# Second image's statistics placed later, and transfers regrouped between the queues of a hybrid attention kernel

## The chip, the cores and the metric

The program runs on one core of one Trainium2 chip. The metric is the device time of one execution in microseconds. Before the change three runs gave 4713.87, 4705.97 and 4712.17 us, so the median is 4712.17. One further execution was profiled: 4709.84 us, of which the span from the first to the last instruction is 4707.9 us.

## The reference

The input is two images of 256 channels and 56 x 56 pixels. Two layers follow each other. Sizes in the quoted code: `IMGS` = 2, `PIX` = 3136, `CHUNK` = 448 pixels, `CPI` = 7 chunks an image, `NCHUNK` = 14.

```
x = x + window_attention(group_norm(x))          # 7x7 window, 8 heads of 32, relative position terms
t = tokens(x)
n = layer_norm(t)
g = global_attention(n)                          # 8 heads of 32 over the 3136 tokens of an image
l = local_attention(n)                           # 4 heads of 64, window of 5 tokens
f = silu([g, l] @ fus_w1 + b) @ fus_w2 + b
u = layer_norm(n + f);  u = layer_norm(u + ffn(u))
t = t + u
t = t + mixture(layer_norm(t))                   # top 2 of 8 experts, gelu
```

## The kernel before

Each engine has a program of its own, written out by hand, and they meet only in semaphores. The program is a row of blocks; at the end of a block all engines wait for each other. SP (SyncE) issues nearly all transfers in the order in which they are written, and a wait in that order holds everything behind it. Five blocks matter here.

**`project_maps`** makes, for each of two images, the maps for window attention. For each image it runs `NG` = 78 groups through six PSUM banks, copied out by ScalarE and VectorE in turn: 16 "n" groups (query map, staged in `nstage`, two halves, stored to `nmap`), 16 "v" groups (value map, `vstage`, four buffers, stored to `vmap`), 14 "c" groups (from `c_start` to `c_end`; the map `cmap` stays in SBUF), 16 "h" and 16 "w" groups (row and column terms, made from `cmap`). SP stores the n and v results as they come, and then the three parts of `caug` (`cmap`, `rowsc`, `colsc`), 24 transfers an image, lines 346 to 357. Only then does its loop come to image 2: one-hot loads for the next block (line 329), two map loads (line 332), and image 2's stores (line 337). The group norm of image 2 is computed during image 1: VectorE takes partial statistics between its v copies, and `aggregate` closes them after the last pair; TensorE averages over groups with two small matmuls at `c_start` and `c_start + 4` (`group_mean`, line 491, and `group_deviation`); VectorE and ScalarE finish with `deviation`, `variance`, `root`, `inverse` and `normalise`.

**`window_attention`** runs 14 strips of 4 tiles and 2 head groups. SP loads the strips (`load_strip`, line 630 for `hcaug`), the residual and later the values; at the start ScalarE's queue loads the values of the first four tiles (`load_values`, line 613, 12 transfers) and the one-hot rows for odd strips (line 172, 8 transfers), ahead of its first Exp (line 748).

**`project_tokens`** makes q, k and v of both attentions, chunk by chunk, in seven turns of two chunks. SP stores nine results a chunk (line 937). Ahead of the last turn SP also loads the first three chunks for local attention (`load_local`, five transfers a chunk: twice q, k, values, mask, lines 844 to 849).

**`attend_locally`** runs 14 chunks of four tiles of 112 tokens. A chunk's inputs have three buffers (`LBUF`). When the output of chunk c is normalised, SP stores it and loads chunk c + 3 into the buffer that it frees.

**`global_attention`** first loads q, k and v of the first pair of heads for both images (`load`, 12 transfers an image, lines 1409 to 1417), fills constants (`kks` on GpSimd, `kvs` on VectorE, lines 1559 to 1561), computes the maxima of the first chunk (`kmps`, line 1484), and then runs the long loop.

Of the kernel before, what the change touches and what calls it, by code (L numbers as in the profile page):

```python
# [6 lines left out]
F16 = mybir.dt.float16  # L7
# [167 lines left out]
def project_maps(nc, io, sc, cmap, rowsc, colsc, naug0, c_stored, r_stored, w_stored, ld_h, ld_s):  # L175

    NVB = 4
    with ExitStack() as ctx:
# [127 lines left out]
        with nc.Block() as block:  # L306
            @block.sync
            def _(sp):
# [13 lines left out]
                for b in range(IMGS):  # L322
# [21 lines left out]
                    aug = lambda g, h, rows: sc["caug"][g * HPG + h, rows, b * PIX:(b + 1) * PIX]  # L344
                    flat = lambda part: part.rearrange("p s t r c -> p (s t r c)")
                    wait_all_evacuated(sp, b * NG + c_end)
                    for g in range(NHG):
                        for h in range(HPG):
                            sp.dma_start(aug(g, h, slice(0, HD)), flat(cmap[h * HD:(h + 1) * HD, g, :, :, :, :])).then_inc(c_stored, 16)
                    for g in range(NHG):  # L350
                        wait_all_evacuated(sp, b * NG + c_end + SROWS * (g + 1))
                        for h in range(HPG):
                            sp.dma_start(aug(g, h, slice(HD, HD + WROWS)), flat(rowsc[h * WROWS:(h + 1) * WROWS, g, :, :, :, :])).then_inc(r_stored, 16)
                    for g in range(NHG):
                        wait_all_evacuated(sp, b * NG + w_start + WW // XG * (g + 1))
                        for h in range(HPG):
                            sp.dma_start(aug(g, h, slice(HD + WROWS, AUG)), flat(colsc[h * WCOLS:(h + 1) * WCOLS, g, :, :, :, :])).then_inc(w_stored, 16)
# [5 lines left out]
            @block.gpsimd  # L363
            def _(g):
                nc.gpsimd.memset(xpad[:, :, :, :], 0.0).then_inc(cleared, 1)
                nc.gpsimd.memset(bdwide, 0.0).then_inc(cleared, 1)
                g.wait_ge(cleared, 2)
                for naug in naug0:
                    nc.gpsimd.memset(naug[AUG // 32 * 32:P, :, :, :], 0.0).then_inc(padded, 1)

            @block.vector
            def _(v):
# [74 lines left out]
                for n in range(IMGS * NG):  # L447
                    b, i = divmod(n, NG)
                    if evac_engine(n) == 1:
# [3 lines left out]
                        if b + 1 < IMGS:  # L453
# [18 lines left out]
            def _(a):  # L472
# [5 lines left out]
                for n in range(IMGS * NG):  # L478
                    b, i = divmod(n, NG)
                    if evac_engine(n) == 0:  # L480
# [3 lines left out]
                        if b + 1 < IMGS and i == c_start + 6:  # L484
# [2205 lines left out]
```

## Time and profile before

| what | value |
|---|---|
| median of three runs | 4712.17 us |
| profiled execution | 4709.84 us |
| its span | 4707.9 us |
| TensorE busy | 4177.4 us (89%) |
| VectorE busy | 3100.2 us (66%) |
| ScalarE busy | 2461.3 us (52%) |
| GpSimd busy | 492.9 us (10%) |
| mean granted clock of TensorE | 0.945 |

The page cuts the span in 40 slices; a digit is the busy share of a slice in tenths:

```
PE   6759899897769999999999999999996888865995
DVE  3237677664977777777777777777772677764333
DMA  3444444266450020200202020110003222215336
```

PE is TensorE, DVE VectorE, DMA the mean of the 16 transfer engines. A slice is 118 us. The first three hold `project_maps` and the start of window attention; slices 10 to 12 hold the end of the token projections, local attention and the start of global attention.

### The profile page before, as it was taken

How to read it: one execution, taken by the hardware profiler on the slowest of the kernel's cores; microseconds unless marked ns; L12 is line 12 of the kernel's file. 1: busy time of each engine (PE TensorE's matmuls, PEld its weight loads, DVE VectorE, ACT ScalarE, POOL GpSimd, SP SyncE). 2: the span in 40 equal slices, each digit the busy share in tenths (PEclk: the TensorE clock that was granted, in tenths of full speed). 3: DMA queues.
4: the chain of work that ended last, by engine and by line, in shares of the span. 5: the costliest groups of instructions: out<-in, count | busy, mean ns of one | idle time of the engine just before them, and what ended most of it. 6: DMA issues, size and time to landing. Idle time of an engine off the chain costs nothing. (4 is left out here: it accounts for less than half of the span.)

```text
span 4707.9 us, 92392 instructions
## 1 busy us (share of the span) xinstructions
PE 4177.4 (89%) x31712; PEld 2404.4 (51%) x31712; DVE 3100.2 (66%) x5586; ACT 2461.3 (52%) x4172; POOL 492.9 (10%) x398
## 2 busy tenths in 40 slices
PE   6759899897769999999999999999996888865995
PEld 4536666565634444444444444455552444434994
DVE  3237677664977777777777777777772677764333
ACT  1116566454425555555555555555553566654662
POOL 1000000000000000000000000000001466632331
PEclk9979999898979999999999999999997999987996
DMA  3444444266450020200202020110003222215336
GB/s 131 130 114 96 96 105 104 96 209 213 144 127 30 31 59 32 59 31 33 59 32 59 31 59 31 44 47 31 32 31 101 77 89 92 78 46 154 118 91 196
DMA packets 290183, 392.81 MB, mean 83 GB/s; under 512 B 84755, under 2 KB 264783, under 8 KB 280946
## 3 DMA queue, kind: packets, MB, share of 16 engines
q1 hardware_dynamic: 264554, 290.09, 23.1%
q10 hardware_dynamic: 13480, 69.22, 3.6%
q0 software_dynamic: 11776, 28.14, 1.7%
q8 instruction: 281, 4.60, 0.4%
q14 instruction: 92, 0.75, 0.1%
HBM read 193.42 MB, written 193.85 MB: 82 GB/s over the span
## 5 line engine op out<-in xcount | busy, mean ns | idle before, releaser
L1546 ACT ACTIVATE kprob<-kscore 128x896 f32<-128x896 f32 x1400 | 1278.2, 917 | 948.2 <-PE kscore L1500 948.2
L1576 DVE TENSOR_REDUCE kpart<-kmps 128x1 f32<-128x448 f32 x2744 | 1581.1, 621 | 254.6 <-PE kmps L1484 248.3
L1510 PE MATMUL kacc<-kprob,kvs 128*64 128x448 f32 x5600 | 1305.7, 543 | 10.0 <-ACT kprob L1546 10.0
L1484 PE MATMUL kmps<-kks,kqs 96*64 96x448 f16 x5488 | 927.4, 359 | 27.2 <-DMA kvs<-scratch_gv 25.9
L1500 PE MATMUL kscore<-kqs,kks 97*64 97x448 f16 x5600 | 775.4, 354 | 14.8 <-DMA kqs<-kmt 7.8
L1484 PEld LDWEIGHTS kmps<-kks,kqs 96*64 96x64 f16 x5488 | 323.3, 109 | 499.9 <-DVE kpart L1576 213.4
L1500 PEld LDWEIGHTS kscore<-kqs,kks 97*64 97x64 f16 x5600 | 328.9, 110 | 452.0 <-issue 321.0
L1510 PEld LDWEIGHTS kacc<-kprob,kvs 128*64 128x64 f32 x5600 | 384.9, 137 | 236.0 <-ACT kprob L1546 103.3
L674 PE MATMUL hscore<-hnaug,hcaug 128*112 128x280 f32 x896 | 250.7, 424 | 64.3 <-DMA hcaug<-scratch_caug 23.6
L1594 DVE COPY kaccs<-kacc 128x448 f32<-128x448 f32 x56 | 35.0, 625 | 304.9 <-PE kacc L1510 304.9
L619 ACT COPY hprobT<-htps 100x448 f32<-100x448 f32 x224 | 117.7, 533 | 206.6 <-PE htps L689 205.4
L674 PEld LDWEIGHTS hscore<-hnaug,hcaug 128*112 128x112 f32 x896 | 154.2, 182 | 128.4 <-issue 65.7
L748 ACT ACTIVATE hprob<-hscore,hnmax 112x280 f32<-112x280 f32 x448 | 216.0, 502 | 0.0
L689 PE MATMUL htps<-hident,hprob 112*100 112x112 f32 (+1 forms) x1344 | 190.8, 269 | 22.5 <-ACT hprobT L619 20.4
L773 DVE TENSOR_REDUCE hnmax<-hscore 112x2 f32<-112x560 f32 x224 | 155.6, 735 | 34.8 <-PE hscore L674 34.8
L689 PEld LDWEIGHTS htps<-hident,hprob 112*100 112x100 f32 (+1 forms) x1344 | 124.7, 127 | 103.7 <-DVE hprob L792 59.4
L1467 POOL DMA_DIRECT2D scratch_grden<-krden x16 | 8.3, 519 | 1603.3 <-DVE krden L1599 1600.4
L2513 DVE COPY exs<-etps 128x1024 f16<-128x1024 f16 x56 | 38.7, 692 | 203.0 <-PE etps L2408 203.0
L2438 PE MATMUL eops<-ew,ehs 128*128 x1344 | 166.8, 277 | 0.0
L2420 PE MATMUL ehps<-exs,ew 128*128 128x256 f16 x1344 | 157.9, 275 | 3.7 <-DVE ew L2524 2.1
L2169 DVE RECIPROCAL mstd<-mstd 128x448 f32<-128x448 f32 x42 | 123.9, 2950 | 56.5 <-ACT mstd L2078 56.5
L1951 PE MATMUL mps<-matt,mwc 128*128 128x448 f16 x672 | 141.5, 369 | 21.7 <-DMA mtiles<-in_tiles_dram 18.4
(267 smaller groups left out, 5137.3 us busy)
## 6 DMA issues: line engine op xcount, KB each, us to landing
scratch_xrows<-kfill ACTq DMA_DIRECT2D x56, 1040.0 KB, 3.9
ext<-scratch_xrows SPq DMA_DIRECT2D x56, 260.0 KB, 3.0
hcaug<-scratch_caug SPq DMA_DIRECT2D x28, 462.0 KB
cy<-scratch_yrows SPq DMA_DIRECT2D x28, 448.0 KB, 11.8
hnaug<-scratch_nmap SPq DMA_DIRECT2D x28, 434.0 KB
hvwin<-scratch_vmap SPq DMA_DIRECT2D x104, 100.0 KB
kqs<-scratch_gq SPq DMA_DIRECT2D x48, 196.0 KB, 5.9
kks<-scratch_gk SPq DMA_DIRECT2D x24, 392.0 KB, 7.5
```

The lines of the kernel that those rows point to most:

```text
L674: last = nc.tensor.matmul(score[0:TILE, h, 0:NKEY], caug[half][g][:, h, x, :], naug[half][g][:, h, :, x * TCOLS:x * TCOLS + WCOLS], start= ...
L689: last = nc.tensor.transpose(bank[0:NK[b], c:c + TILE], prob[:, p, h, K0[b]:K0[b] + NK[b]], ident[0:TILE, 0:TILE])
L748: nc.scalar.activation(prob[:, g, h, :], score[0:TILE, h, 0:NKEY], ACT.Exp, bias=nmax[:, g, h:h + 1], accum_out=psum[:, g, h:h + 1]).then_ ...
L773: nc.vector.tensor_reduce(nmax[:, g, 2 * j:2 * j + 2], score[0:TILE, 2 * j:2 * j + 2, 0:NKEY], AX.X, ALU.max, negate=True).then_inc(maxed, 1)
L1484: last = nc.tensor.matmul(mps[h * QT:(h + 1) * QT, m % NMB, 0:CHUNK], qs[target][0:SPLIT, chunk, h, j * QT:(j + 1) * QT], ks[target][0:SPL ...
L1500: ins = nc.tensor.matmul(score[c:c + QT, kt % 2, h, 0:CHUNK], ks[s][:, h, first_key(kt) + c:first_key(kt) + c + QT], qs[s][:, qc, h, :], s ...
L1510: ins = nc.tensor.matmul(acc[at:at + 2 * HD, 0:CHUNK], vs[s][:, kt, h, :, :].rearrange("p a d -> p (a d)"), prob[:, kt % NPB, h, :], start ...
L1546: nc.scalar.activation(prob[:, kt % NPB, :, :], score[:, kt % 2, :, 0:CHUNK], ACT.Exp, scale=float(HD) ** -0.5).then_inc(expd, 1)
L1576: nc.vector.tensor_reduce(part[:, j, kc:kc + 1], mps[:, m % NMB, 0:CHUNK], AX.X, ALU.max).then_inc(reduced, 1)
L1951: last = nc.tensor.matmul(bank, w[:, wp, k, m * P:(m + 1) * P], data[:, xp, k, :], start=k + part == 0, stop=not more and k == tiles - 1 a ...
L2420: last = nc.tensor.matmul(hps[:, n % 2, j // 2, j % 2 * SLOTS:(j % 2 + 1) * SLOTS], w1[:, wp, bass.ds(e, 1), k * HID + j * P:k * HID + (j ...
L2438: last = nc.tensor.matmul(out, hs[:, n % NH, hp, j, s * P:(s + 1) * P], w2[:, wp, bass.ds(e, 1), j * C:(j + 1) * C].rearrange("p e n -> p ...
```

## The change

In `project_maps` the steps of image 2's group norm come later in image 1's row of groups, and the 24 `caug` stores of each image are issued by GpSimd instead of SP. In `window_attention` all first loads are on SP, in a new order. In `project_tokens` GpSimd issues the first three chunks' local loads, after the second turn's stores, and SP none. In `attend_locally` GpSimd issues the loads of chunk c + 3 and fills the constants of global attention; SP issues the first global loads, one part each ahead of chunks 2 to 9. The tiles and semaphores of global attention are created earlier for it, and local attention's work tiles one level further out.

```diff
             def _(g_):   # project_maps, GpSimd; the same loop is removed from SP
...
+                for b in range(IMGS):
+                    wait_all_evacuated(g_, b * NG + c_end)
+                    for g in range(NHG):
+                        for h in range(HPG):
+                            g_.dma_start(aug(g, h, slice(0, HD)), flat(cmap[h * HD:(h + 1) * HD, g, :, :, :, :])).then_inc(c_stored, 16)
+                    for g in range(NHG):
+                        wait_all_evacuated(g_, b * NG + c_end + SROWS * (g + 1))
+                        for h in range(HPG):
+                            g_.dma_start(aug(g, h, slice(HD, HD + WROWS)), flat(rowsc[h * WROWS:(h + 1) * WROWS, g, :, :, :, :])).then_inc(r_stored, 16)
+                    for g in range(NHG):
+                        wait_all_evacuated(g_, b * NG + w_start + WW // XG * (g + 1))
+                        for h in range(HPG):
+                            g_.dma_start(aug(g, h, slice(HD + WROWS, AUG)), flat(colsc[h * WCOLS:(h + 1) * WCOLS, g, :, :, :, :])).then_inc(w_stored, 16)
...
-                            if i == c_start + 1:
+                            if i == c_start + 9:
                                 deviation(b + 1)
-                            if i == c_start + 5:
+                            if i == c_start + 13:
                                 variance(b + 1)
-                            if i == c_start + 7:
+                            if i == c_end + 1:
                                 inverse(b + 1)
-                            if i == c_end + 1:
+                            if i == c_end + 3:
                                 normalise(b + 1, 0)
-                            if i == c_end + 5:
+                            if i == c_end + 7:
                                 normalise(b + 1, 1)
...
-                        if b + 1 < IMGS and i == c_start + 6:
+                        if b + 1 < IMGS and i == c_end:
                             root(b + 1)
...
-                        if b + 1 < IMGS and i == c_start:
+                        if b + 1 < IMGS and i == c_start + 8:
                             group_mean(b + 1)
-                        if b + 1 < IMGS and i == c_start + 4:
+                        if b + 1 < IMGS and i == c_start + 12:
                             group_deviation(b + 1)
...
                 load_strip(0)
+                load_values(sp, 0)
                 load_res(0)
+                for m in range(1, NV):
+                    load_values(sp, m)
                 load_strip(1)
+                for g in range(NHG):
+                    load_onehots(nc, io, sp, naug[1], g, ld_h[1])
                 load_res(1)
...
-                for m in range(NV):
-                    load_values(a, m)
-                for g in range(NHG):
-                    a.wait_ge(padded[1][g], 1)
-                    load_onehots(nc, io, a, naug[1], g, ld_h[1])
...
+def load_global(sc, sp, qs, ks, vs, loaded, p, s, part):
...
+    if part < 3:
...          two loads of q and one of k
+    else:
...          three loads of v
...
-                sp.dma_start(inputs[4][:, :], io["ident"]).then_inc(l_ld_w, 16)
-                sp.wait_ge(zeroed, 64)
-                for half in range(2):
-                    sp.wait_ge(stored[half], 16 * NSTORE * 2)
-                for c in range(LBUF):
-                    load_local(nc, io, sc, sp, inputs, l_ld, c)
-                body(NI - 1)
+                peeled(sp, NI, body)
...
+                g.wait_ge(l_consts, 3)
+                g.dma_start(inputs[4][:, :], io["ident"]).then_inc(l_ld_w, 16)
+                g.wait_ge(zeroed, 64)
+                for half in range(2):
+                    g.wait_ge(stored[half], 16 * NSTORE * 2)
+                for c in range(LBUF):
+                    load_local(nc, io, sc, g, inputs, l_ld, c)
...
                 for c in range(NCHUNK):
+                    if 2 <= c < 10:
+                        load_global(sc, sp, qs, ks, vs, loaded, 0, (c - 2) // 4, (c - 2) % 4)
                     sp.wait_ge(normed, (c + 1) * TPC)
                     sp.dma_start(chan(sc["lo"])[:, :, c * CHUNK:(c + 1) * CHUNK], o[:, c % 2, :, :]).then_inc(stored[c % 2], 16)
-                    if c + LBUF < NCHUNK:
-                        load_local(nc, io, sc, sp, inputs, ld, c + LBUF)
...
+            @block.gpsimd
+            def _(g):
+                for half in range(2):
+                    g.wait_ge(p_stored[half], 16 * 9 * NI)
+                for s in range(IMGS):
+                    nc.gpsimd.memset(ks[s][SPLIT:SPLIT + 1, :, :], MSCALE).then_inc(k_consts, 1)
...          and three memsets of vs, each waiting for the one before
+                for c in range(NCHUNK - LBUF):
+                    g.wait_ge(normed, (c + 1) * TPC)
+                    load_local(nc, io, sc, g, inputs, ld, c + LBUF)
...
-                for s in range(IMGS):
-                    load(0, s)
-                sp.wait_ge(consts, 2)
+                sp.wait_ge(consts, 9)
```

## Rows read from the trace of the kernel before

**Rows 1.** Windows: start:end, length, busy us (instructions) of PE, PEld, DVE, ACT, POOL; PEclk, DMA share, GB/s.
```profile
164.70:183.70 19.00, 0.98 (x3) 0.18 (x1) 0.00 (x0) 0.00 (x0) 0.00 (x0) 0.65 0.47 123
290.50:308.70 18.20, 0.00 (x0) 0.00 (x0) 6.06 (x3) 0.00 (x0) 6.04 (x3) 0.50 0.89 169
308.70:334.60 25.90, 4.05 (x8) 2.32 (x8) 1.48 (x2) 1.25 (x1) 0.00 (x0) 0.50 0.39 98
1142.00:1164.70 22.70, 0.00 (x0) 0.00 (x0) 0.32 (x1) 0.11 (x1) 0.00 (x0) 0.60 0.83 287
1164.70:1359.00 194.30, 148.47 (x1568) 122.05 (x1568) 180.50 (x280) 93.89 (x281) 0.00 (x0) 0.95 0.44 128
1362.10:1382.30 20.20, 0.00 (x0) 0.02 (x1) 3.32 (x8) 0.00 (x0) 10.56 (x2) 0.50 1.01 213
```

**Rows 2.** Waits of TensorE, 60 to 300 us: total us, times, longest.
```profile
PE gps L524 <- ACT gnstage L256: 18.7, 1, 18.7
PE gps L491 <- DVE gmv L388: 13.3, 1, 13.3
```

**Rows 3.** Timeline of VectorE, last v and c copy per image: start, length, what.
```profile
94.70 0.42 DVE L256 COPY gvstage<-gps 124x256 f32<-124x256 f32 x1 [3.69 <-DMA scratch_vmap<-gvstage]
...
115.48 0.62 DVE L256 COPY gc<-gps 128x448 f32<-128x448 f32 x1 [2.46 <-PE gps L518]
...
236.97 0.42 DVE L256 COPY gvstage<-gps 124x256 f32<-124x256 f32 x1 [4.56 <-DMA scratch_vmap<-gvstage]
...
251.61 0.62 DVE L256 COPY gc<-gps 128x448 f32<-128x448 f32 x1 [2.46 <-PE gps L518]
```

**Rows 4.** Timeline of SP's queue where it turns to image 2.
```profile
153.76 7.91 SPq L172 DMA_DIRECT2D hnaug<-in_onehot_dram  x8
161.77 2.90 SPq L165 DMA_DIRECT2D hnaug<-scratch_nmap  x2
164.77 20.07 SPq L337 DMA_DIRECT2D scratch_nmap<-gnstage  x3
```

**Rows 5.** Timelines of SP, TensorE and ScalarE at the start of window attention.
```profile
292.10 1.38 SPq L630 DMA_DIRECT2D hcaug<-scratch_caug  x2
...
308.77 4.05 PE L674 MATMUL hscore<-hnaug,hcaug 128*112 128x280 f32 x8 [23.61 <-DMA hcaug<-scratch_caug]
...
319.42 13.91 ACTq L172 DMA_DIRECT2D hnaug<-in_onehot_dram  x8
...
334.65 0.49 ACT L748 ACTIVATE hprob<-hscore,hnmax 112x280 f32<-112x280 f32 x1
...
369.68 2.14 PE L674 MATMUL hscore<-hnaug,hcaug 128*112 128x280 f32 x8
```

**Rows 6.** Timelines of SP and VectorE at the end of the token projections.
```profile
1110.89 0.37 SPq L937 DMA_DIRECT2D scratch_gq<-iqk  x1
...
1115.06 0.98 SPq L937 DMA_DIRECT2D scratch_lv<-ivst  x1
...
1141.62 0.69 DVE L1120 SCALAR_TENSOR_TENSOR ivst<-ips,ibvl 112x512 f32<-112x512 f32 x1 [0.62 <-PE ips L1000]
...
1162.95 1.23 SPq L937 DMA_DIRECT2D scratch_lv<-ivst  x1
```

**Rows 7.** Timelines of SP and TensorE in local attention.
```profile
1186.97 0.39 SPq L1195 DMA_DIRECT2D scratch_lo<-lout  x1
...
1204.39 1.05 PE L1210 MATMUL lscore<-lkb,lqb 128*112 128x116 f32 x8
```

**Rows 8.** Lines of GpSimd: count, busy us, mean ns of one; idle before.
```profile
L1926 POOL DMA_INDIRECT scratch_xrows<-mrows,mslot x112 | 119.2, 1064 | 123.2 <-ACT mrows L2103 78.7 <-issue 29.9 <-DVE my L2163 10.0
...
L1454 POOL MEMSET kks<- 1x6272 f16 x2 | 10.6, 5321 | 477.4 <-POOLq L1188 477.4
L1462 POOL DMA_DIRECT2D kden<-scratch_gden x16 | 8.5, 535 | 595.8 <-DMA scratch_gden<-kaccs 595.3
```

**Rows 9.** Lines of VectorE in local attention, one of its five.
```profile
L1281 DVE TENSOR_REDUCE lnmax<-lsm 112x4 f32<-112x464 f32 x56 | 35.6, 636 | 1.9
```

More of the change, by code:

```diff
@@ L343, in _ @@
                                      vstage[:, s % NVB, 0:w, :]).then_inc(vstored[s % NVB], 16)
-                    aug = lambda g, h, rows: sc["caug"][g * HPG + h, rows, b * PIX:(b + 1) * PIX]
-                    flat = lambda part: part.rearrange("p s t r c -> p (s t r c)")
-                    wait_all_evacuated(sp, b * NG + c_end)
-                    for g in range(NHG):
[L348 to L357, printed above, removed]
                 for half in nstored:
@@ L831, in token_projections @@
         inputs = (q, k, val, mask, ident, ones)
+        sm = sb("lsm", [TILE, 2, 2, 2, LKEY])
+        nmax = sb("lnmax", [TILE, 2, LHEADS])
+        bias = sb("lbias", [TILE, 2, LHEADS])
+        prob = sb("lprob", [TILE, 2, LHEADS, LKEY])
+        probT = sb("lprobT", [LKEY, 2, LHEADS, TILE])
+        rden = sb("lrden", [P, CT, TILE])
+        o = sb("lout", [P, 2, CT, CHUNK])
+        work = (sm, nmax, bias, prob, probT, rden, o)
         ld_w, ld, consts = sem("l_ld_w"), [sem(f"l_ld{i}") for i in range(LBUF)], sem("l_consts")
@@ L834, in token_projections @@
         project_tokens(nc, io, sc, inputs, ld_w, ld, consts, stored, zeroed)
-        attend_locally(nc, io, sc, inputs, ld_w, ld, consts, stored, zeroed)
+        qs = [sb(f"kqs{s}", [SPLIT + 1, CPI, 2, CHUNK], F16) for s in range(IMGS)]
+        ks = [sb(f"kks{s}", [SPLIT + 1, 2, PIX], F16) for s in range(IMGS)]
+        vs = [sb(f"kvs{s}", [P, KT, 2, 2, HD]) for s in range(IMGS)]
+        loaded, k_consts = [sem(f"k_loaded{s}") for s in range(IMGS)], sem("k_consts")
+        attend_locally(nc, io, sc, inputs, work, ld_w, ld, consts, stored, zeroed, qs, ks, vs, loaded, k_consts)
+        attend_globally(nc, io, sc, qs, ks, vs, loaded, k_consts)
+def load_global(sc, sp, qs, ks, vs, loaded, p, s, part):
+    toks = slice(s * PIX, (s + 1) * PIX)
+    if part < 3:
+        qp, kp = ((0, 0), (0, 1), (1, 0))[part]
+        rows = slice(part * HD, (part + 1) * HD)
+        for h in range(2):
+            sp.dma_start(qs[s][rows, :, h, :], sc["gq"][qp][bass.ds(p * (2 * HD) + h * HD, HD), toks]
+                         .rearrange("d (c n) -> d c n", n=CHUNK)).then_inc(loaded[s], 16)
+        sp.dma_start(ks[s][rows, :, :], sc["gk"][kp][bass.ds(p * (2 * HD), 2 * HD), toks].rearrange("(h d) n -> d h n", h=2)).then_inc(loaded[s], 16)
+    else:
+        full = (KT - 1) * P
+        for h in range(2):
+            cols = bass.ds(p * (2 * HD) + h * HD, HD)
+            sp.dma_start(vs[s][:, 0:KT - 1, h, 0, :], sc["gv"][s * PIX:s * PIX + full, cols].rearrange("(t p) n -> p t n", p=P)).then_inc(loaded[s], 16)
+        cols = bass.ds(p * (2 * HD), 2 * HD)
+        sp.dma_start(vs[s][P - KLAST:P, KT - 1, :, 0, :], sc["gv"][s * PIX + full:(s + 1) * PIX, cols].rearrange("p (h n) -> p h n", h=2)).then_inc(loaded[s], 16)
 def load_local(nc, io, sc, sp, inputs, ld, c):
@@ L1333, in global_attention @@
         sem = lambda n: ctx.enter_context(nc.semaphore(n))
-        qs = [sb(f"kqs{s}", [SPLIT + 1, CPI, 2, CHUNK], F16) for s in range(IMGS)]
-        ks = [sb(f"kks{s}", [SPLIT + 1, 2, PIX], F16) for s in range(IMGS)]
-        vs = [sb(f"kvs{s}", [P, KT, 2, 2, HD]) for s in range(IMGS)]
         prob = sb("kprob", [P, NPB, 2, CHUNK])
@@ L1348, in global_attention @@
         mps = pb("kmps", [P, NMB, 512])
-        consts = sem("k_consts")
-        loaded = [sem(f"k_loaded{s}") for s in range(IMGS)]
         scored = sem("k_scored")
@@ L1445, in group @@
                         ge(sp, (weighed, (p * IMGS + s + 1) * (CPI * KT) + NPB), tick=tick)
-                        load(p + 1, s)
+                        for part in range(4):
+                            load_global(sc, sp, qs, ks, vs, loaded, p + 1, s, part)
                 pairs(sp, group)
@@ L1452, in _ @@
             def _(g):
-                for s in range(IMGS):
-                    last = nc.gpsimd.memset(ks[s][SPLIT:SPLIT + 1, :, :], MSCALE)
-                last.then_inc(consts, 1)
                 def group(p, s, last):
@@ L1557, in _ @@
             def _(v):
-                for s in range(IMGS):
-                    nc.vector.memset(vs[s][:, 0:KT - 1, :, 1, :], 1.0)
-                    nc.vector.memset(vs[s][P - KLAST:P, KT - 1, :, 1, :], 1.0)
-                    nc.vector.memset(vs[s][0:P - KLAST, KT - 1, :, :, :], 0.0)
                 nc.vector.memset(den[:, :], 1.0).then_inc(dstep, 1)
```

48 lines of the change are left out of this document (17 added, 31 removed).

## The prediction

> **What bounds the kernel now.** I read the page first: its 40 slices show TensorE busy for nine tenths of the span, with dips near slices 1 to 3 and 10 to 12, and these are the stages that the diff touches (those from slice 30 on are not). The chain that ended last is a few per cent long and lies at the end of the program, so it says nothing about them. So I went on by stage: the windows view for stretches in which TensorE stands still, the waits view for what ended each pause, and the timeline by engine for what stood ahead of it in a queue.
>
> The windows [rows 1] show five stretches with almost no matmul: TensorE busy 0.98 of 19.0 us at 164.7, 0 of 18.2 and 4.05 of 25.9 us from 290.5 to 334.6, 0 of 22.7 us at 1142.0, 0 of 20.2 us at 1362.1. The waits [rows 2] add one: 13.3 us for VectorE's statistics of the second image. No compute engine is busy for much over half of any of them. A queue or a transfer holds each, and all engines resume together, so time saved there moves everything behind it. I add such savings up to the end of the program; the long stages between (window attention, projections, global loop) keep their length.
>
> **The change part by part.** Times are those of the profiled execution: 4709.84 us, span 4707.9. It lies 2.3 us under the median 4712.17.
>
> *(a) Statistics of image 2 later.* Before, TensorE stops at the first c group until VectorE has aggregated, and this comes only after the last pair of value groups, whose copies go at the pace of their stores. With the two small matmuls at c_start + 8 and + 12, six c groups can fill the banks while the v copies drain. Image 2 has no such statistics and is the measure: from the start of its last v copy to that of its last c copy are 251.61 - 236.97 = 14.64 us, in image 1 115.48 - 94.70 = 20.78 [rows 3]. I take the difference, 6.1 us. It can't be below 0, as nothing is added, nor above the wait of 13.3 [rows 2]. The normalisation moves by one copy on VectorE; sixteen h groups and w_start to the end still lie between it and the first matmul that needs it. Root and inverse come at c_end, both ahead of it in order. Cost 0; without that cover it would be their own few tenths.
>
> *(b) Map parts on GpSimd's queue.* SP sends 24 caug stores of image 1 in order, each set waiting for its copies, then eight one-hot loads from 153.76, two map loads, and only at 164.77 the first nmap store of image 2 [rows 4], though both copying engines are idle from there on, 0.00 of 19.0 us each [rows 1]. Both staging halves stay full, the six banks fill, and TensorE waits 18.7 us [rows 2]. After the change SP reaches the one-hots as soon as the last value store of image 1 is out (some us after the last v copy at 94.70, [rows 3]) and waits for image 2's first copy with an empty queue. I take 18.7. Below: 0, if the stores stay late for another reason. Above: 19.0, the whole stretch. GpSimd must issue 24 transfers per image. Its nearest rows are 0.52 to 1.06 us for one [rows 8], so 13 to 26 us beside copies that make them ready one set after another. The four after the last column copy take 2 to 4 us before the barrier, as on SP; I charge 1 us.
>
> *(c) Ordered loads for window attention.* The first Exp runs at 334.65 because ScalarE first issues 12 value loads and 8 one-hot loads, until 333.33, although the scores it needs were started at 308.77 [rows 5]. Block start is 290.5, so 44.2 us. After: SP's strip loads are out 3.0 us after the start (293.48); they now lead the queue, with the values behind them and strip 2 last. Landing took 15.3 us in the crowd (308.77 - 293.48); alone, 0.95 MB at the 169 GB/s of that stretch [rows 1] takes 5.6. I take 11, nearer to the crowd's half, as the stores of (b) still drain. Scores and first maximum add 4.05 + 0.74. First Exp at 18.8, gain 25.4; the bounds give 21.0 and 30.8. What is late next: strip 2 and its one-hots, needed 35.0 us after the first Exp [rows 5], so at 54 in the new order. The old crowd had issued everything 42.8 us after the block start, the one-hots last. Cover 11 us; if it is gone, each us late is a us lost, and I charge 1.
>
> *(d) Local loads on GpSimd.* In the last turn SP issues 15 loads ahead of the final stores, so the last store leaves at 1164.18, though its data were ready at 1142.31 [rows 6]. A chunk's eight stores need 5.15 us when nothing is ahead (1110.89 to 1116.04). The block then ends near 1147.5: 16.7 us. Bounds 0 and 21.9 (1164.18 - 1142.31). The loads themselves move to the time after the second turn, beside the projections; I charge 1 us for delayed stores, and at worst they give back all 16.7.
>
> *(e) Local attention's own loads.* A chunk's normalised output leaves at 1186.97 and the chunk three later is first read at 1204.39 [rows 7]: GpSimd has 17.4 us to emit five transfers and land them. Emission: q 2 x 128, k 256, values 464 and mask 112 rows make 1088; 1.064 us for 128 rows [rows 8] gives 9.0 us (2.7 if each transfer costs what a small one does, 5 x 0.535). Landing is between 0 and the 20.2 us of the first global load; I take 5, a quarter of it, as these loads come one chunk at a time. 14 is under 17.4: cost 0. GpSimd's new memsets (2 x 5.3 us for kks, [rows 8], at most as much again for kvs) end before its first load is due, 22 us after the start. Per us above 17.4 the stage would lose 11/3 us: 11 chunks behind three buffers.
>
> *(f) First global loads during local attention.* The 20.2 us stretch at 1362.1 is TensorE waiting for twelve loads, transfer engines at 1.01 [rows 1]. With those in place it needs only its constants: I leave 0.7 us, gain 19.5, bounds 0 and 20.2. Cover: local attention moves data 0.44 of 194.3 us = 86 us; two images of global loads add 2 x 20.4 = 41; 127 of 194 fit. The six memsets leave VectorE's queue, which hid under the same wait: 0.
>
> By the rows the transfers of all five places are held by order, with one weak spot: the share is 0.83 at 1142.0 and 0.89 at 290.5 [rows 1]. The Trainium skill, "DMA: Bandwidth & Descriptors", section "Issuing engines are not separate DMA queues", says that transfers issued by scalar, sync or gpsimd all run on the same 16 engines, and that spreading the issue saves only the sequencer's time. The trace agrees in part: 0.83 and 0.89 leave little room there, 0.47 and 0.39 leave much. By that rule (b) to (d) would give only what the transfer engines had idle; the result is rival 2.
>
> **The sum.** 6.1 + 18.7 + 25.4 + 16.7 + 19.5 = 86.4; less 1 + 1 + 1 for what I charged and 1 for slower transfers, 82. 4709.84 - 82 = 4628 us.
>
> **Rivals.**
> 1. *A new wait in local attention.* The global loads share the engines with the chunk loads, and landing takes the full 20.2 us: 9.0 + 20.2 - 17.4 = 11.8 us late, times 11/3 = 43. Time 4628 + 43 = 4671. For it: the kvs loads have 128-byte rows. Against: the room of 67 us above. Chance 0.10.
> 2. *The transfers are the limit, not their order.* Then (b) saves 19.0 x (1 - 0.47) = 10, (c) 18.2 x 0.11 + 25.9 x 0.61 = 17.8, (d) 22.7 x 0.17 = 3.9, with (a) and (f) as above: 57, so 4653. For it: the 0.83 at 1142.0. Against: the block end there waits for issue, not landing. Chance 0.12. The rule cited above is this one.
> 3. *Slower: GpSimd can't emit beside VectorE.* In local attention VectorE is busy 180.5 of 194.3 us [rows 1]. If it shuts GpSimd out while it runs, emission and landing may need over 17.4 + 82 x 3/11 = 39.8 us a chunk, and from there on the kernel is slower; at four times my emission, 36 + 8, the loss is 97 and the time 4725. Against: GpSimd's 112 scatters [rows 8] ran at 1.06 us each in the stages near slice 32 of the page, where VectorE shows 0.7, and the reduction of 464 elements takes 636 ns [rows 9], 1.4 ns each, an ordinary rate. Chance 0.05. The Trainium skill, "SBUF — State Buffer", section "SBUF: two separate sides", states this trap for VectorE's two-port performance modes, during which GpSimd can't write descriptors. No run here shows it.
> 4. *The change does not do what it says in (b):* SP stays held by another wait ahead of the nmap stores. Then 18.7 is missing: 4647. Its waits there (one-hot padding, image 1's stores) were met long before, so I give it 0.03 and leave the forecast 0.70.
>
> **How the numbers follow.** Predicted 4628. The forecast's own range: all upper bounds, 6.1 + 19.0 + 30.8 + 21.9 + 20.2 = 98, give 4612; 20 us less than my sum gives 4648. To hold 8 in 10 I reach over rivals 2 and 4 to 4656; rivals 1 and 3 stay out (0.15). A measurement of this kernel can tell about 0.2%, 9.4 us. Forecast and rivals 1, 2 and 4 are faster, 0.95, and rival 3 is slower, 0.05; 0.01 of each I put within 0.2%, for several losses together or for rival 3 at its turning point: 0.94, 0.02, 0.04.
>
> **What would show it.** (a) no wait of TensorE for the aggregated statistics at the first c group; (b) nmap stores of image 2 sent within a few us of their copies and no wait for gnstage; (c) first Exp about 19 us after the block start, and scores of strip 2 without a wait for one-hots; (d) first local score about 6 us after the last projection copy; (e) 14 chunks of local attention still in about 194 us; (f) first kmps matmul within 1 us of the block start. The prediction is wrong if the chunks grow longer, if a wait for loads takes the place of the one removed, or if the long stages change length.

## The result: half of the forecast gain

The changed kernel took 4670.2 us (median of four runs, 4664.3 to 4680.0) against 4709.86 us before (4706.0 to 4713.9): ratio 0.9918, 95% interval 0.9898 to 0.9937. It is faster by 40 us (the two profiled executions lie 39 us apart). The forecast was 82 us, 4628 us, with a range of 4612 to 4656; the measured time lies above the range. It lies where rival 1 had put its time (4671), but that is mostly a coincidence, as the traces show.

The way to compare two traces of the same work is to follow one instruction at a time: the start of the same instruction before, less its start after, is by how much the changed kernel is ahead there. The last column is the forecast, summed up to the same point.

| start of | before | after | ahead | forecast |
|---|---|---|---|---|
| last column copy of the maps (VectorE) | 285.20 | 261.12 | 24.1 | 24.8 |
| first memset of window attention (GpSimd) | 290.49 | 272.98 | 17.5 | 23.8 |
| first Exp | 334.65 | 285.16 | 49.5 | 49.2 |
| row-sum reciprocal, first tile of strip 2 | 375.34 | 337.54 | 37.8 | 48.2 |
| token projections, reciprocal of chunk 6 | 997.09 | 959.95 | 37.1 | 48.2 |
| the same of chunk 8 | 1031.75 | 1009.71 | 22.0 | 47.2 |
| first maximum of local attention | 1167.42 | 1129.27 | 38.2 | 63.9 |
| last output of its chunk 0 | 1186.48 | 1152.96 | 33.5 | 62.9 |
| last output of its chunk 13 | 1358.60 | 1338.68 | 19.9 | 62.9 |
| first maximum of global attention | 1383.04 | 1343.16 | 39.9 | 82 |
| last output row | 4703.69 | 4665.05 | 38.6 | 82 |

Read downwards, the five gains are all there, each near its size or above it: 24.1 for the first two together, then 32.0, 16.1 and 20.0 us. Between them the lead falls five times: 6.6 us at the block end, 11.7 at strip 2, 15.1 in one chunk of the projections, 4.6 in the first chunk of local attention and 13.6 in the later ones. The forecast had charged 4 us for all of these.

The windows of the changed kernel, beside [rows 1] (start:end, length, busy us of PE, PEld, DVE, ACT, POOL; granted clock, DMA share, GB/s):

```profile
144.60:154.60 10.00, 10.00 (x25) 4.58 (x25) 2.02 (x3) 1.24 (x3) 0.00 (x0) 1.00 0.54 177
...
261.70:273.00 11.30, 0.00 (x0) 0.00 (x0) 0.00 (x0) 0.02 (x1) 1.99 (x5) 0.56 0.34 89
273.00:282.20 9.20, 0.04 (x1) 0.07 (x1) 6.06 (x3) 1.26 (x1) 6.03 (x3) 0.50 0.61 151
319.40:329.50 10.10, 0.00 (x0) 0.00 (x0) 1.55 (x6) 0.65 (x4) 0.00 (x0) 0.59 0.21 72
930.00:946.00 16.00, 16.00 (x95) 10.13 (x93) 10.26 (x13) 8.53 (x15) 0.00 (x0) 1.00 0.66 200
946.00:958.00 12.00, 12.00 (x80) 8.77 (x79) 7.02 (x10) 5.25 (x9) 11.96 (x15) 1.00 0.99 260
958.00:980.00 22.00, 10.83 (x75) 7.82 (x73) 4.69 (x4) 3.80 (x7) 0.06 (x1) 0.84 0.98 273
980.00:997.00 17.00, 16.35 (x67) 8.39 (x68) 11.60 (x14) 9.67 (x16) 0.00 (x0) 0.80 0.65 204
...
1120.30:1126.50 6.20, 0.00 (x0) 0.00 (x0) 0.00 (x0) 0.06 (x1) 0.00 (x0) 0.74 0.86 293
1126.50:1342.00 215.50, 152.28 (x1568) 125.80 (x1568) 186.32 (x280) 93.75 (x281) 57.73 (x63) 0.91 0.69 147
1342.00:1343.10 1.10, 0.68 (x4) 0.36 (x6) 0.13 (x2) 0.00 (x0) 0.00 (x0) 0.50 0.00 0
...
1177.00:1287.00 110.00, 78.33 (x821) 64.82 (x819) 93.86 (x147) 47.91 (x145) 28.12 (x36) 0.94 0.96 188
```

The first row answers to the 19.0 us of image 2's first map stores: TensorE is busy throughout. The 44.2 us from block start to first Exp are 12.2 now, the 22.7 at the end of the projections are 6.2, the 20.2 at the global start about one. Four stretches are new or longer. TensorE stands still from 261.7 to 273.0 with a block that won't end (some 5 us in the kernel before), and from 319.4 to 329.5 with the transfer engines at 0.21. From 946 on they are at 0.98 to 0.99, and from 958 on TensorE is busy for 10.8 of 22 us. Local attention takes 212.6 us from its first score to its last output, and 215.5 to the end of its block, where the kernel before took 194.3 to its last output; the share is 0.96 in its middle.

What ended these pauses, from the waits view (TensorE's three rows and VectorE's one: total us, times, longest), each from its own stretch:

```profile
PE hscore L680 <- DMA hnaug<-in_onehot_dram: 10.5, 1, 10.5
...
PE ips L1006 <- DMA ixin<-scratch_x: 11.8, 1, 11.8
...
DVE ixl L1132 <- DMA scratch_lv<-ivst: 16.5, 1, 16.5
...
PE lscore L1252 <- DMA lmaskb<-in_lmask_dram: 12.4, 6, 5.7
```

And from the timelines of GpSimd, SyncE's queue and VectorE (start, length, what, idle before):

```profile
262.23 1.97 POOL L370 DMA_DIRECT2D scratch_caug<-gcolsc  x4 [8.78 <-DVE gcolsc L267]
272.98 1.59 POOL L738 MEMSET hcaug<- 64x1792 f32 x1 [8.79 <-POOLq L306]
...
291.27 23.03 SPq L172 DMA_DIRECT2D hnaug<-in_onehot_dram  x8
...
1131.07 5.32 POOL L1231 MEMSET kks<- 1x6272 f16 x1 [173.01 <-DMA scratch_lv<-ivst]
1131.41 5.00 DVE L1326 TENSOR_SCALAR lbias<-lnmax 112x4 f32<-112x4 f32 x1
```

GpSimd has issued its last store at 264.2 and its own queue holds the block until 273.0. SyncE needs 23 us to issue eight one-hot loads. VectorE's tiny bias operation, 0.17 us as a rule, takes 5.00 beside a memset.

### The profile page after: what moved, and what is told of

Read it like the earlier page. It is cut to its first block and busy times, and to the rows that moved or that the text cites. A ratio compares the mean times of both kernels' runs of the same rounds, so it can differ in the third digit from the quotient of the medians.

```text
span 4669.2 us, 92394 instructions
## 1 busy us (share of the span) xinstructions
PE 4184.3 (90%) x31712; PEld 2407.5 (52%) x31712; DVE 3102.8 (66%) x5580; ACT 2459.7 (53%) x4172; POOL 581.5 (12%) x523
## 5 line engine op out<-in xcount | busy, mean ns | idle before, releaser
L749 ACT ACTIVATE hprob<-hscore,hnmax 112x280 f32<-112x280 f32 x448 | 215.7, 501 | 11.7 <-DVE hnmax L774 11.7
L695 PE MATMUL htps<-hident,hprob 112*100 112x112 f32 (+1 forms) x1344 | 191.6, 270 | 22.2 <-ACT hprobT L620 19.9
## 6 DMA issues: line engine op xcount, KB each, us to landing
cy<-scratch_yrows SPq DMA_DIRECT2D x28, 448.0 KB, 12.9
```

The source lines that it names most:

```text
L695: last = nc.tensor.transpose(bank[0:NK[b], c:c + TILE], prob[:, p, h, K0[b]:K0[b] + NK[b]], ident[0:TILE, 0:TILE])
L749: nc.scalar.activation(prob[:, g, h, :], score[0:TILE, h, 0:NKEY], ACT.Exp, bias=nmax[:, g, h:h + 1], accum_out=psum[:, g, h:h + 1]).then_ ...
```

## The experiments

My theory after this comparison: the forecast gains are real, and four places give some back, each by a mechanism of its own (local attention by two, the memset and the loads). The rival in each case: the loss has another cause, or mending it only moves it. Each kernel below is the changed kernel with one edit. The lead at the last column copy differed from run to run, 24.1 to 30.8 us, in all eleven traces that keep the first two parts of the change, and the executions of one kernel lie 8 to 22 us apart; so I read each verdict from the fall of the lead within its own stage, and the total only beside it.

**Column stores of image 2 on SyncE.**

```diff
-  (GpSimd)  for g in range(NHG): wait for its column copies; 4 stores    # image 2
+  (SyncE)   the same 8 stores, after the last vmap store, own semaphore
```

> The changed kernel, with the eight column stores of the second image sent by SyncE instead of GpSimd (own semaphore). Theory: the first block ends 8.8 us after GpSimd's last store leaves (264.2 to 273.0) because GpSimd's closing drain, 9.28 us, waits for its own transfers; SyncE's stores left the block end 0.7 us after the last issue before. So the block ends near 266 and the first Exp comes about 6 us earlier, 4664 us. But what is saved here may be taken back by the second strip's wait for one-hots, 10.5 us at 319 to 329.5, if those loads keep their own length; the block's start then still moves by 6 us and they with it, so I expect it to stay. Rival: the end waits for something else that ends at 272.8 (the stores of the engine before, landing); then the block end stays within 1 us of 273.0 and the time at 4670.

Measured: 4665.8 us. The lead stays at 27.9 from the last column copy to the block's first memset, where it had fallen by 6.6. SyncE's queue:

```profile
247.03 14.90 SPq L348 DMA_DIRECT2D scratch_caug<-gcolsc  x8
262.60 0.75 SPq L646 DMA_DIRECT2D hident<-in_ident_dram  x1
```

The next block starts 0.7 us after SyncE's last store is issued (261.93), against 8.8 us after GpSimd's. So it is GpSimd's end of block, and not the data, that held it.

**One-hot loads on GpSimd.**

```diff
-  (SyncE, after values and strip 1)  load_onehots(..., sp, naug[1], g, ld_h[1])
+  (GpSimd, after its memsets)        g.wait_ge(padded[1][j], 1); load_onehots(..., g, naug[1], j, ld_h[1])
```

> The changed kernel, with the eight one-hot loads of the second window buffer moved from the end of SyncE's first queue to GpSimd, which issues them right after its memsets (about 279 instead of 291 to 314). Theory: of the 50.7 us that the first window step had gained, 12.9 are lost at 319.4 to 329.5 where the scores of strip 2 wait for these loads, since they are last in a long queue. Earlier issue ends the wait: the lead at strip 2 stays near 50, time 4670 - 11 = 4659 us, bounds 4655 to 4663. Rival: these loads are slow in themselves or the transfers together are the limit; then the wait stays at 8 to 12 us or moves into the first loads (first Exp later than 12.2 us after the block start), time 4668 to 4672.

Measured: 4651.9 us, ratio 0.9890 (0.9870 to 0.9911), beyond the better bound. TensorE's wait is gone and the lead doesn't fall at strip 2: 52.9 to 54.1 us. GpSimd's timeline and the landing of the tile's transfers:

```profile
275.66 4.04 POOL L172 DMA_DIRECT2D hnaug<-in_onehot_dram  x8 [0.30 <-POOL hnaug L738]
...
DMA to landing us min/median/max: 3.4/6.4/9.8
```

Eight issues take 4.0 us here and 23.0 on SyncE, and the last lands by 289 (279.2 + 9.8); from SyncE the scores had to wait until 329.5, 38 us after the first issue. From GpSimd's queue the loads are not slow: the rival falls. The stage explains 12.9 of the 18.3 us between the two medians; the rest is not shown to come from this edit. The edit also does two things at once, another queue and an issue 12 us earlier in the block (6.3 us after its start instead of 18.3), and no run separates them. The Trainium skill, "DMA: Bandwidth & Descriptors", section "Why a DMA increments its semaphore by 16 and not by 1", says that a transfer is split over the largest number of engines, up to 16, that divides the slowest dimension of both sides, and names GpSimd's direct copies as a partial exception; these loads have 34 rows, so by that rule two engines serve each on SyncE's queue. The traces agree: the semaphore of the eight loads is updated 24 times in the changed kernel, eight times at the issues and 16 times later, two for each load, and 128 times here, 16 for each. In the changed kernel the first of the 16 comes 20.5 us after the first issue (311.8) and the last 17.7 us later, so more than half of the 38 us had passed before any of these data landed.

**First local loads spread.**

```diff
-  wait for chunks 0 to 3; load_local chunks 0, 1, 2
+  for c in 0, 1, 2: wait for 4 + 2 c chunks; load_local chunk c
```

> The changed kernel, with the fifteen local loads that GpSimd issues during the token projections spread: one chunk's five loads after chunks 4, 6 and 8 instead of all after chunk 4. Theory: the burst fills the transfer engines (share 0.99 from 946 to 980, usual share there 0.64 to 0.67), the stores and the next input wait behind it, and the lead falls from 37.1 to 20.7 us in one turn. Spread, each turn carries 1.34 MB more, some 6 us of all engines in a turn that leaves 6 us idle: the lead stays at 33 to 37, time 4670 - 14 = 4656 us, bounds 4654 to 4662. Rival: it is GpSimd's descriptor work or the order behind the loads, not the sum of the transfers; then each of the three turns loses about 5 us and the time stays at 4668 to 4672.

Measured: 4659.7 us. The lead falls from 43.1 to 39.3 us over the projections, 3.8 instead of 15.1. Windows of the two chunks into which the first two sets fall:

```profile
940.00:957.00 17.00, 17.00 (x104) 11.24 (x103) 11.16 (x13) 8.90 (x15) 4.00 (x5) 1.00 0.97 296
...
974.00:991.00 17.00, 17.00 (x105) 11.21 (x103) 12.08 (x14) 9.18 (x16) 3.99 (x5) 1.00 0.98 295
```

One set lifts the share from 0.66 to 0.97 and TensorE stays busy for all 17 us; three sets at once did not fit. The loss was the sum of the transfers in one chunk, not GpSimd's work.

**Memsets at the global start.**

```diff
-  (local attention, GpSimd)   memset kks row, kvs columns
+  (global attention, GpSimd)  the same; TensorE waits for them ahead of the first scores
```

> The changed kernel, with the eight memsets of the global attention's constants moved from the start of local attention to the start of global attention on the same engine, and TensorE's wait for them put ahead of the first scores instead of ahead of the first maxima. Theory: in the first chunk of local attention VectorE's small scalar operation takes 5.00 us instead of 0.17 while GpSimd's memset of 5.32 us runs, and the lead falls by 4.8 us there (38.15 to 33.3). Without it the lead stays at 38, time 4670 - 4.8 = 4665 us. Rival: the first chunk's loss is the late landing of loads and not the memset, and then nothing changes, 4670; or the memsets now hold the same kind of operation at the global start, and the loss moves there.

Measured: 4660.3 us. The lead no longer falls in the first chunk of local attention (41.9 to 44.2 us instead of 38.2 to 33.5), and the global start still gives 20.2. The bias operation in the changed kernel and in this one, from the view of its tile (ns, min/median/max):

```profile
L1326 DVE TENSOR_SCALAR lbias<-lnmax x56: 170/170/5003, 1129.9 to 1330.7; 112x4 f32<-112x4 f32 x56
```
```profile
L1317 DVE TENSOR_SCALAR lbias<-lnmax x56: 169/170/242, 1126.2 to 1320.6; 112x4 f32<-112x4 f32 x56
```

**Global loads back at the global start.**

```diff
-  (SyncE, local attention)  if 2 <= c < 10: load_global(..., 0, (c - 2) // 4, (c - 2) % 4)
+  (SyncE, global attention) all eight parts first
```

> The changed kernel, with the global attention's first loads moved back from local attention to the start of global attention (the memsets stay where the change put them). Theory: the 13.6 us that local attention loses from its fifth chunk on (lead 33.5 to 19.9) come from sharing the transfer engines with these loads, share 0.98 to 1.05 there against 0.44 before. Without them the chunks run at the old pitch of 13.27 us on GpSimd's loads alone, the lead at the block end is 33 us, and the global start pays its 20.2 us again: 4670 + 6.5 = 4676 us. Rival: GpSimd's queue is late by itself (4.0 us to issue, 5 to 15 us to land); then local attention loses the 13.6 us all the same and the time is 4670 + 20 = 4690 us.

Measured: 4671.5 us. After the memsets' chunk the lead is 39.3 at the end of every chunk to the last: with GpSimd's loads alone local attention loses nothing, and the rival falls. A window of the kernel before, the same of this kernel and, for the price, TensorE's wait at the global start:

```profile
1188.00:1338.00 150.00, 114.69 (x1264) 93.38 (x1262) 145.28 (x228) 74.84 (x227) 0.00 (x0) 1.00 0.54 156
...
1150.00:1300.00 150.00, 114.90 (x1264) 93.61 (x1264) 145.28 (x227) 75.11 (x227) 41.81 (x53) 1.00 0.61 153
```
```profile
PE kmps L1506 <- DMA kvs<-scratch_gv: 26.3, 1, 26.3
```

Part (f) as it was made is thus worth 20.0 less 13.6, some 6 us. The totals, 4671.5 and 4670.2, are too near to show it.

**Local loads back on SyncE, global loads where the change put them.**

```diff
-  (GpSimd)  wait normed; load_local(..., g, inputs, ld, c + LBUF)
+  (SyncE)   wait normed; load_local(..., sp, ...); then the chunk's store
```

> The changed kernel, with the local loads of chunk 3 on moved back to SyncE's queue, ahead of the chunk's store, while the global loads stay on SyncE during local attention. Theory (the transfer engines are shared): local attention loses about the same 13.6 us, within 4 us either way; time 4666 to 4675 us. Rival (GpSimd's queue is the cause): the loss goes, time 4670 - 13 = 4657 us.

Measured: 4682.1 us; the lead falls by 26.8 us from the end of chunk 0 to that of chunk 13 (44.0 to 17.2). Both sides missed: the loss is neither the same nor gone, it doubles. SyncE's queue in this kernel, and what VectorE waited for:

```profile
1205.87 7.44 SPq L883 DMA_DIRECT2D lmaskb<-in_lmask_dram  x1
1213.35 0.85 SPq L1225 DMA_DIRECT2D scratch_lo<-lout  x1
1214.24 7.77 SPq L866 DMA_DIRECT2D kvs<-scratch_gv  x2
1222.05 1.86 SPq L868 DMA_DIRECT2D kvs<-scratch_gv  x1
1223.96 1.70 SPq L878 DMA_DIRECT2D lqb<-scratch_lq  x2
```
```profile
DVE lout L1337 <- DMA scratch_lo<-lout: 19.5, 8, 8.5
```

Single issues of a mask or of values take up to some 7 us there (the row of 7.77 is two issues, 0.9 and 6.8), and the chunk's store and the next local loads stand behind them; VectorE's waits for stores are 19.5 of the 26.8 us. So one queue for both is worse than two, 26.8 us against 13.6, with the local loads ahead of the store; in the kernel before, the store went first, and no run here has that order beside the global loads.

**The two queues exchanged.** Local loads on SyncE, the eight global parts on GpSimd.

> The changed kernel, with the two queues of local attention exchanged: the local loads from chunk 3 on go out on SyncE as in the kernel before, the global attention's first loads on GpSimd, one part after each of chunks 1 to 8. With both on SyncE local attention had lost 26.8 us from its second chunk on, with local loads on GpSimd 13.6, with no global loads none. Theory: transfers of one queue start in order, so local loads behind a global part on SyncE wait for it, and apart from that the engines are shared; with the queues apart again, whichever has which, the loss is near 13.6 (10 to 17) and the time 4668 to 4676 us. Rival: SyncE's queue is the slower way for local loads beside other transfers, or GpSimd serves them first; then the loss stays over 22 us and the time at 4678 or more.

Measured: 4668.0 us; the lead falls from 43.1 to 25.5, 17.5 us, just over the theory's 10 to 17 and well under the rival's 22. TensorE waits for loads for 2.2 us only, VectorE for stores that stand behind them:

```profile
DVE lout L1339 <- DMA scratch_lo<-lout: 13.7, 6, 5.4
```

With separate queues the loss is of a like size whichever has which, but that doesn't show one cause: the share is 0.74 from 1150 to 1256 here, 0.88 in the changed kernel, and VectorE's 13.7 us for stores, which this edit too puts behind the local loads, are most of the loss. That the global loads cost the changed kernel its 13.6 us is shown by moving them back; how much of the loss here is the order of loads and store stays open.

**Fewer loads during local attention.** With the memsets at the global start, and:

```diff
+  (local attention)   q and k of image 1 of the first head pair, after chunks 1, 4 and 7
+  (global attention)  its values, then all of image 2; TensorE waits for q and k, and for the values ahead of the scores
```

> The kernel with the memsets at the global start, and in addition only the nine q and k loads of the first image during local attention (chunks 2, 5 and 8); the first image's values and all of the second image's loads follow at the start of global attention, where the maxima need q and k alone. Theory: three of eight parts, none of them with 128-byte rows, leave the transfer engines room, and the 13.6 us are not lost: 4670 - 4.8 - 12 = 4653 us, bounds 4651 to 4658. Rival: the values are needed before they land at the global start (33 us of maxima, loads of 20 us each image), and up to 10 us come back there; or local attention loses as before, 4665.

Measured: 4649.8 us, ratio 0.9873 (0.9851 to 0.9896). Local attention loses 2.2 us (43.9 at chunk 0's end to 41.7 before the last), the global start gives 20.2, and the late values cost nothing: TensorE's waits in the two stages.

```profile
PE lscore L1243 <- DMA lmaskb<-in_lmask_dram: 2.7, 3, 1.4
PE kacc L1538 <- ACT kprob L1574: 0.3, 2, 0.2
```

**Parts (a) and (b) undone, each alone.** First the statistics at their old places, then all caug stores back on SyncE.

> The changed kernel with its first part undone: the second image's statistics at the places of the kernel before. Theory: TensorE stops again for VectorE's aggregate at the first c group; from the start of VectorE's last v copy of image 1 to that of its last c copy the trace shows 26.8 us again instead of 20.4, and the run is 6 us longer, 4676 us. Rival: with the caug stores gone from SyncE the staging of the values drains early enough that the aggregate is no longer last; then the stretch stays near 20.4 us and the time at 4670.

> The changed kernel with the caug stores back on SyncE, all of both images. Theory: TensorE's wait of 18.7 us for the nmap staging of image 2 comes back (20 us by the leads of the two traces), and the closing drain of GpSimd, 6.6 us, goes: 4670 + 20 - 6.6 = 4684 us. Rival: the gain of the first block came from the statistics alone, or the one-hot loads hold SyncE wherever they stand; then the time stays within 5 us of 4665.

Measured: 4670.8 and 4681.8 us. TensorE's longest wait in the first kernel's maps:

```profile
PE gps L492 <- DVE gmv L389: 9.7, 1, 9.7
```

In the second kernel, SyncE's queue where it turns to image 2, and TensorE's longest wait:

```profile
148.33 7.90 SPq L172 DMA_DIRECT2D hnaug<-in_onehot_dram  x8
156.33 2.90 SPq L165 DMA_DIRECT2D hnaug<-scratch_nmap  x2
159.33 29.95 SPq L337 DMA_DIRECT2D scratch_nmap<-gnstage  x7
```
```profile
PE gps L523 <- ACT gnstage L256: 18.2, 1, 18.2
```

With (a) undone, the stretch from VectorE's last v copy of image 1 to its last c copy is 21.5 us; in the changed kernel it is 15.1. The theory's figures stand some 5 us higher (26.8 and 20.4), as they start at VectorE's v copy before the last; the difference of 6.4 is the one expected. The 6 us don't show in the total, which is no finer than that, nor at the end of the maps: the lead at the last column copy is 25.7 us without (a), inside the 24.1 to 30.8 of the kernels with it. Between the last n copy and the last v copy of image 2, where copies wait for the stores of the values, the lead grows by 2.2 us here and falls by 2.6 in the changed kernel. So how much of (a) is left beside (b) is not shown. With (b) undone the old queue and the old wait are back, the lead at the last column copy is 5.8 us, which is (a) alone, and the block end costs nothing: 12 us slower than the changed kernel where 14 were expected.

**All mends together; and again with the first local loads in six pieces.** The one-hots on GpSimd, the columns on SyncE, the spread loads, late memsets and few global loads; then q and mask, k and values, one pair after each of chunks 4 to 9.

> All mends together: column stores of the second image on SyncE, one-hot loads on GpSimd ahead, the local first loads spread over three turns, the memsets and five of eight parts of the global first loads at the global start. Theory: the four places at which the change gave back 6.6, 12.9, 15.1 and 18.2 us are separate, so that the gains add: 4670 - 6 - 11 - 14 - 4.8 - 12 = 4622 us, bounds 4617 to 4632. Rival: they share the transfer engines and one mend brings the next stall; then less than two thirds of the 48 us, over 4638.

> All mends together, with the local first loads in six pieces (q and mask, then k and values, of one chunk after each of chunks 4 to 9) instead of three. With three the lead fell by 6.0 us in one turn of the token projections, from 60.65 to 54.6, and by 3.7 in local attention. Theory: a piece of some 0.65 MB fits into the 6 us that a turn leaves the transfer engines, and the 6 us stay: 4616.5 - 5 = 4611 us. Rival: the turn's loss is not the sum of the transfers but each GpSimd transfer standing in the way of the stores; then six pieces lose as much as three, 4614 to 4618 us.

Measured: 4616.5 us (4612.9 to 4621.4), ratio 0.9808 (0.9790 to 0.9825), and 4620.1, ratio 0.9812 (0.9797 to 0.9828). The mends add up: 53.7 us below the changed kernel, where 48 were expected. With three sets the lead fell by 6.0 us over three chunks of the projections (4.4 by their end) and by 3.7 in local attention; with six pieces it does neither, and the windows of the chunks that carry them all look like this one:

```profile
976.00:993.00 17.00, 17.00 (x103) 11.07 (x102) 10.87 (x13) 8.93 (x15) 1.09 (x2) 1.00 0.83 262
```

At the first maximum of global attention the six pieces are 97.8 us ahead of the kernel before, the three sets 91.2. At the last output row it is 91.8 and 93.0. The stages between are the same code in both, and over all runs they moved the lead by -7.8 to +2.0 us. So the stage went as the theory said, and whether the total gains from it stays open.

## Why the prediction was wrong

Step by step, as it was put on record:

- *(a)* 6.1 forecast. The stretch that it was read from fell from 20.8 [rows 3] to 15.1: 5.7, right there. Alone it brings 5.8 us to the end of the maps (the run without (b)); beside (b) that is not shown. Its own upper bound was 13.3; the sum of all upper bounds took 6.1 for it, a slip that changed nothing here.
- *(b)* 18.7 forecast. From image 2's first map copy to its last c copy the kernel before takes 99.2 us (152.41 to 251.61), the changed one 82.9, and the other runs with this part 76.3 to 81.1: 16.3 to 22.9 gained. Right. Its last term failed: "2 to 4 us before the barrier, as on SP; I charge 1 us". It costs 6.6, for GpSimd's queue closes a block only 8.8 us after its last store.
- *(c)* The first Exp came 12.2 us after the block start, not 18.8: 32.0 gained instead of 25.4, a little over the upper bound, as the first scores waited 9.2 us and not 14. The cover failed: the step took "issued everything 42.8 us after the block start" for landed, and set the need at 54. The need came at 46 (319.05 - 272.98), with the earlier Exp; the one-hots landed at 56.5. TensorE's wait was 10.5 us, the lead fell by 11.7, charged 1.
- *(d)* The block end gave 16.1 of 16.7. The loads beside the projections, charged 1, cost 15.1. The step named the worst case, 16.7, and did not work out the turn in which they fall: one set raises a 17 us window from 0.66 to 0.97, 5.3 us of all engines, so three are 16, where 17 x 0.34 = 6 are left.
- *(e)* "cost 0" held for the loads by themselves, with both sizes off: emission was 4.0 us (0.60 + 0.60 + 0.72 + 1.51 + 0.56), under half of my 9.0, and landing was not 5. The mask, last of the five and issued 3.4 us behind the first, landed 9.8 us after its issue with the global loads moved back, 13.2 in all, and no chunk waited. In the changed kernel it took 14.8 in the middle, up to 20.2; 3.4 + 14.8 is over 17.4, and six chunk starts waited, which is the price of (f). It failed for the memsets: they were costed by what they hold up on GpSimd, and they held VectorE, 4.6 us. The mask's landing with the global loads moved back, and in the changed kernel:

```profile
DMA to landing us min/median/max: 9.4/9.8/10.9
...
DMA to landing us min/median/max: 9.7/14.8/20.2
```

- *(f)* 20.0 of 19.5 at the global start. Its cover failed: I set 127 us of transfers against the 194 us of the whole stage, but the eight parts go out in chunks 2 to 9, 8 x 13.27 = 106 us. There the local loads alone take 0.61 of the transfer engines from GpSimd (0.54 from SyncE before; 0.44 is the mean with the chunks that load nothing), some 65 us, and the 41 that I had put for the global parts make 106: by this estimate nothing is left, and the share is 0.96.

So the mechanisms of the gains were right, with (a) beside (b) left open, and the failed terms are five covers, the last term of (b) and those of (c), (d), the memsets in (e) and (f): 4 us charged and 51.6 measured (6.6 + 11.7 + 15.1 + 4.6 + 13.6).

Of the rivals, 1 has the right mechanism for 13.6 of these, confirmed when the global loads were moved back and the loss went; its price of 43 was three times too high, since emission was shorter and only six chunks waited. That its 4671 is the measured time is chance. Rival 2 falls for (b) and (d), whose stretches gave all they had, and for the first Exp of (c); its limit showed at other places, where the loads went. Of the Trainium skill's rule that it rested on ("DMA: Bandwidth & Descriptors", section "Issuing engines are not separate DMA queues"), the traces agree that the queues share the engines (the mask from GpSimd lands 14.8 us after its issue beside SyncE's global loads, 9.8 without them); that a change of queue saves little, the sequencer's time alone, they don't bear out: TensorE's wait of 18.7 us in (b) went with the queue and came back with it (18.2), and the eight one-hot loads were down 13.3 us after their first issue from GpSimd, 38 from SyncE.

Rival 3 falls: with the global loads moved back VectorE was busy 145 of 150 us, GpSimd's issues took 0.56 to 1.53 us each, and local attention lost nothing. The trap that I cited for it exists in the other direction. The same section of the Trainium skill, "SBUF — State Buffer", "SBUF: two separate sides", says that whichever of the two engines starts first on their shared ports keeps them for its whole instruction. The trace agrees where the memset of 5.32 us ran: the bias operation that came 0.34 us behind it took 5.00 and ended with it; two more of them, 0.70 and 1.36 us long, ended with shorter memsets. Reciprocals and the larger additions beside the second such memset kept their 1.56, 0.39 and 0.63 us. Rival 4 falls, as SyncE sent image 2's maps with no pause.

## What to carry over

A transfer or a memset that is moved "beside other work" needs a sum for the very stretch in which it will run: what share of the transfer engines that stretch leaves, not the mean of the stage, and when the data must have landed, not when the last load is issued. Check what the new engine does to its neighbours and at the block's end, too; here five such covers, none hard to mend, took 52 of 92 us. Spreading loads over more of the time, and loading only what the next stage needs first, gave them back.

## What the hardware showed unexpectedly

- A block whose last stores are on GpSimd's queue ended 8.8 us after the last issue, on SyncE's 0.7.
- Eight one-hot loads of 34 rows took 23.0 us to issue on SyncE behind other first loads (7.9 in the maps, [rows 4]) and 4.0 on GpSimd, and were down 13.3 us after the first issue instead of 38; as data landed, each load made two semaphore updates on SyncE and 16 on GpSimd.
- GpSimd issued a whole set of local loads in 4.0 us, with VectorE busy 11.2 of 17 us and with 145 of 150 alike, while a memset on GpSimd stretched VectorE's smallest operation from 0.17 to 5.00 us.
- After the stall in the projections TensorE's granted clock had a mean of 0.80 over the next 17 us, though it was busy for 16.35 of them. It stood still for 11.8 us up to 980.65, and then ran 6.15 us at the lower of its two levels, 1.2 GHz, by estimate 3.1 us more than at the upper; with the pause that makes 14.9 of the 15.1 us lost there:

```profile
973.10:980.60 7.50, 0.00 (x0) 0.00 (x0) 1.09 (x1) 0.05 (x1) 0.00 (x0) 0.50 0.82 288
980.65:986.80 6.15, 6.15 (x13) 2.55 (x14) 4.55 (x7) 1.99 (x3) 0.00 (x0) 0.50 0.12 38
986.80:997.00 10.20, 10.20 (x56) 5.84 (x55) 6.54 (x6) 7.58 (x14) 0.00 (x0) 1.00 1.00 311
```
